# Layer-2 attention with the two halves of the edges on the two halves of the partitions

**Trace summary.** How to read it: one execution, slowest core, us unless ns; L and a number is a source line. 1 busy time by engine, 2 the same in 40 slices (tenths; PEclk the granted TensorE clock), 3 DMA queues, 4 the chain that set the end, 5 groups by cost and what they waited for, 6 DMA issues and landing times.

```text
span 2383.6 us, 31752 instructions
## 1 busy us (share of the span) xinstructions
PE 1840.0 (77%) x7812; PEld 1240.9 (52%) x7812; DVE 1676.0 (70%) x6502; ACT 1075.9 (45%) x2966; POOL 1383.6 (58%) x1389
## 2 busy tenths in 40 slices
PE   2999999994466868277556667999994999869883
PEld 1999898884342322266455553666562222235552
DVE  5644444438867976499788885999893666678773
ACT  0332222221555756155445554666564555524332
POOL 5777777750016777100177760777575777637776
PEclk9765556556777978555578887999996555556555
DMA  5655555536457776144487762433533999823440
GB/s 116 193 165 153 154 158 159 158 100 240 161 195 229 237 205 183 58 150 148 134 229 214 213 194 91 133 131 124 165 108 111 360 347 314 282 66 101 135 132 28
DMA packets 273498, 403.75 MB, mean 169 GB/s; under 512 B 98887, under 2 KB 115424, under 8 KB 273060
## 3 DMA queue, kind: packets, MB, share of 16 engines
q1 hardware_dynamic: 216108, 308.88, 39.6%
q0 software_dynamic: 43904, 76.05, 12.1%
q10 hardware_dynamic: 13304, 16.80, 2.1%
HBM read 223.76 MB, written 185.49 MB: 172 GB/s over the span
## 4 chain that ended last, share of the span: by engine, by line
POOL 17%; DVE 14%; issue 11%; ACT 8%; PE 4%; DMA 3%; POOLq 1%; SPq 0%; ACTq 0%; DVEq 0%
POOL ring L680 9%; POOL big L680 4%; POOL out_dram L686 4%; DVE stats L696 4%; ACT outr L742 4%; DVE G L1215 3%; ACT big L1940 2%; DMA ring<-x_t,idx 2%; DVE z L2010 1%; DVE mv L705 1%; DVE z L1667 1%; ACT big L1948 1%; ACT hT L1926 1%; PE bank L1683 1%; PE bank L1679 1%
## 5 line engine op out<-in xcount | busy, mean ns | idle before, releaser
L680 POOL DMA_INDIRECT ring<-in_x_dram,idx x392 | 378.5, 966 | 136.3 <-issue 118.5
L742 ACT ACTIVATE outr<-z,rn 128x128 f32<-128x128 f32 x784 | 322.6, 483 | 298.9 <-DMA out_dram<-outr,idx 105.5
L680 POOL DMA_INDIRECT ring<-x_t,idx x280 | 267.5, 955 | 303.5 <-SPq L313 208.9
L680 POOL DMA_INDIRECT ring<-hidden_e,idx x196 | 196.5, 1002 | 234.7 <-DVE idx L1541 168.3
L686 POOL DMA_INDIRECT x_t<-outr,idx x196 | 234.3, 1196 | 161.9 <-ACT outr L742 116.1
L686 POOL DMA_INDIRECT out_dram<-outr,idx x196 | 194.6, 993 | 102.6 <-issue 58.2
L2071 PE MATMUL bank<-DB,z 20*128 20x512 f32 x196 | 201.4, 1129 | 22.9 <-DVE outr L1516 8.3
L1683 PEld LDWEIGHTS bank<-W_s,G 65*128 65x128 f32 (+1 forms) x784 | 166.3, 313 | 66.5 <-issue 64.0
L1082 DVE BATCH_NORM_STATS2 stats<-ring 128x6 f32<-128x128 f32 x196 | 42.7, 281 | 217.2 <-DMA ring<-in_x_dram,idx 217.1
L1683 PE MATMUL bank<-W_s,G 65*128 65x128 f32 (+1 forms) x784 | 183.8, 411 | 0.4 <-DVE G L1215 0.4
L1215 DVE TENSOR_TENSOR_SCAN G<-cont,G,bank 128x512 f32<-128x512 uint8 (+1 forms) x144 | 179.5, 1246 | 6.2 <-PE bank L1752 3.7
(11 more groups left out here) (404 smaller groups left out, 4451.2 us busy)
## 6 DMA issues: line engine op xcount, KB each, us to landing
hT<-in_x_dram SPq DMA_DIRECT2D x194, 256.0 KB
x_t<-outr SPq DMA_DIRECT2D x98, 256.0 KB
ring<-x_e SPq DMA_DIRECT2D x98, 256.0 KB
x_t<-xload SPq DMA_DIRECT2D x48, 512.0 KB, 3.1
xsrc_e<-ring SPq DMA_DIRECT2D x49, 256.0 KB, 2.3
xd_e<-ring ACTq DMA_DIRECT2D x49, 256.0 KB
ring<-xsrc_e SPq DMA_DIRECT2D x49, 256.0 KB
x_t<-xT SPq DMA_DIRECT2D x49, 256.0 KB, 4.3
```

Of the source, the lines that this page charges most:

```text
L680: nc.gpsimd.indirect_dma_start(to(c), None, table, bass.IndirectOffsetOnAxis(ap=idx[:, kind, (g + 1) * GT + c:(g + 1) * GT + c + 1].bitcas ...
L742: ins = nc.scalar.activation(to[:, k, :], frm[:, k, :], ACT.Identity, bias=sc[:, k, 1:2], scale=sc[:, k, 0:1])
```

**Old kernel.**

- time, median of 3: 2380.03 us
- profiled execution, its own time / span: 2385.36 us / 2383.6 us
- busy: PE, DVE, ACT, POOL: 77%, 70%, 45%, 58%
- mean granted TensorE clock: 0.694
- softmax in front of stage d: about 975 to 994 us of the span
- stage d: about 994 to 1177 us

**Computes.**

```python
def gat_layer(x, W, attn_l, attn_r, bias, src, dst, num_nodes):
    H, D = attn_l.shape
    feat = (x @ W).reshape(num_nodes, H, D)
    el = jnp.sum(feat * attn_l[None], axis=-1)
    er = jnp.sum(feat * attn_r[None], axis=-1)
    e = jax.nn.leaky_relu(el[src] + er[dst], NEG_SLOPE)
    m = jax.ops.segment_max(e, dst, num_segments=num_nodes)
    ee = jnp.exp(e - m[dst])
    s = jax.ops.segment_sum(ee, dst, num_segments=num_nodes)
    alpha = ee / s[dst]
    msg = feat[src] * alpha[:, :, None]
    rst = jax.ops.segment_sum(msg, dst, num_segments=num_nodes)
    return rst + bias.reshape(1, H, D)
h = gat_layer(x, W1, al1, ar1, b1, src, dst, N_NODES)      # 4 heads of 16
h = jax.nn.elu(h.reshape(N_NODES, -1))
h = gat_layer(h, W2, al2, ar2, b2, src, dst, N_NODES)      # 1 head, 64 in, 128 out
```

**Modification.** Stage d goes by 25 pairs of groups, `j` on partitions 0 to 63 and `25 + j` on partitions 64 to 127 (the last pair has only its first half): one set of transposes and one scan for a pair, then one projection for each group. `W2_s` lies twice, at partitions 0 and 64; the bias moves from its 65th row to a matmul of its own, ones against a row of 512. The carry into the second half is now computed in the second softmax too (`turn < 2`): transposes of half of `ee`, a product `mal`, 100 products summed in PSUM, a row, and a matmul of it against one. The projections use four PSUM banks in place of two. The mask of the upper 64 partitions is shifted by 25 groups in stage b and d, and its rest is loaded in stage e.

```diff
-        W2_s = sb("W2_s", [HF + 1, F])
+        W2_s = sb("W2_s", [P, F])
...
-            (W1x[:, 0:HF], W1), (W2_s[0:HF, :], W2), (W2_s[HF:HF + 1, :], rowof(b2)), (raw, L1W),
+            (W1x[:, 0:HF], W1), (W2_s[0:HF, :], W2), (W2_s[HF:P, :], W2), (raw, L1W),
...
-            if spread is None:
+            if turn < 2:
                 pe.wait_ge(S("sm_exp"), turn + 1)
...
-            if spread is None:
-                pe.wait_ge(S("half_dve"), 1)
+            if turn < 2:
+                pe.wait_ge(S("half_dve"), 2 * turn + 1)
                 for t in range(TA):
-                    nc.tensor.matmul(bank[4][0:nh, 0:HF], mal[:, t, :], feat[:, t, 0:HF], start=t == 0, stop=t == TA - 1)
+                    nc.tensor.matmul(bank[4][0:nh, 0:HF], mal[:, t, 0:nh], feat[:, t, 0:HF], start=t == 0, stop=t == TA - 1)
             pe.wait_ge(S("sm_alpha"), turn + 1)
...
-            if spread is None:
-                v.wait_ge(S("half_pe"), 1)
+            if turn < 2:
+                v.wait_ge(S("half_pe"), 3 * turn + 1)
...
+        def halfmask(w, j):
+            return cont[0:w, EP - EA + j * GE:EP - EA + (j + 1) * GE]
...
+        def unit_group(u):
+            return u // 2 + (u % 2) * GA
+
+        def unit_bank(u):
+            return bank[2 + 2 * (u % 2) + (u // 2) % 2]
+
+        def by_pairs(stage):
+            def pairs(i, j):
+                if j % 2 == 0:
+                    stage((RING * i + j) // 2)
+            return pairs
+
+        def d_vector(v):
+            def weighs(j):
+                need(v, "d_tr", j - 1)
+                for n in range(2 if j < GB else 1):
+                    g = n * GA + j
+                    ins = v.tensor_tensor(msg[:, j % 2, :, n * HF:(n + 1) * HF], feat[:, four(g), 0:HF],
+                                          alpha[:, four(g), 0:1].to_broadcast([P, GT, HF]), ALU.mult)
+                ins.then_inc(S("d_msg"), 1)
+
+            def scan(j):
+                s, w = j % 2, halves(j)
+                need(v, "d_tr", j + 1)
+                need(v, "d_scan", j)
+                need(v, "d_mm", 2 * j - 2)
+                ini = G[0:w, 1 - s, GE - 1:GE] if j else cB
+                v.tensor_tensor_scan(G[0:w, s, :], halfmask(w, j), bank[s][0:w, :], ini, ALU.mult, ALU.add) \
+                    .then_inc(S("d_scan"), 1)
+
+            def residual(i, j):
+                u = RING * i + j
+                count(v, "d_mm", i, j)
+                wait(v, f"d_ld{j}", 16 * (i + 1))
+                count(v, "d_row", i, j, 2)
+                v.tensor_tensor(z[:, j % 2], unit_bank(u)[:].rearrange("p (t f) -> p t f", f=F), rload[:, j], ALU.add) \
+                    .then_inc(S("d_z"), 1)
...
+            pipeline(v, [(0, by_pairs(scan)), (2, norm_rate(v, "d")), (-2, by_pairs(weighs)), (2, norm_shift(v, "d")),
+                         (1, residual), (1, norm_stats(v, "d")), (1, norm_var(v, "d"))])
+
+        def d_tensor(pe):
+            def turn(j):
+                s, w = j % 2, halves(j)
+                need(pe, "d_msg", j + 1)
+                need(pe, "d_scan", j - 1)
+                for c in range(GT):
+                    ins = nc.tensor.transpose(bank[s][0:w, c * P:(c + 1) * P], msg[:, s, c, 0:w], ident[:])
+                ins.then_inc(S("d_tr"), 1)
+
+            def project(i, j):
+                u = RING * i + j
+                at = slice((u % 2) * HF, (u % 2 + 1) * HF)
+                need(pe, "d_scan", u // 2 + 1)
+                need(pe, "d_z", u - 3)
+                nc.tensor.matmul(unit_bank(u)[:], ones[0:1, 0:P], brow, start=True, stop=False)
+                for c in range(GT):
+                    ins = nc.tensor.matmul(unit_bank(u)[:, c * F:(c + 1) * F], G[at, (u // 2) % 2, c * P:(c + 1) * P],
+                                           W2_s[at, :], start=False, stop=c == GT - 1)
+                ins.then_inc(S("d_mm"), 1)
+            wait(pe, "d_ones", 1)
+            pipeline(pe, [(-1, by_pairs(turn)), (0, project)])
...
-            attend_tensor(pe, "d", HF, W2_s, 0)
+            d_tensor(pe)
...
-            attend_vector(v, "d", feat, HF, False)
+            d_vector(v)
```

More of the change, by code:

```diff
@@ L220, in program @@
         spare = ring[:, 3, 1, :, :].rearrange("p t f -> p (t f)")
-        W2d, crow, cB = spare[:, 0:2 * HW], spare[0:HEADS, 2 * HW:2 * HW + P], spare[:, 400:401]
+        W2d, crow, cB = spare[:, 0:2 * HW], spare[0:HEADS, 2 * HW:2 * HW + P], hidt[:, 2:3]
         mal = ring[:, 2, 1, :, :].rearrange("p t f -> p (t f)")[:, 0:TA * HEADS].rearrange("p (t h) -> p t h", h=HEADS)
-        spans = cv[:, 9, 0:TA]
+        spans = cv[:, 9, CH - P:CH - P + TA]
         own2 = big[:, 0:2 * TA * FW].rearrange("p (a t f) -> p a t f", a=2, f=FW)[:, :, :, HF + 1]
@@ L297, in shared @@
                     return "g_" + kind + slot, start
-                start += per * (len(range(int(slot), NG, ways)) if slot else GA if t == "b" else NG)
+                start += per * (len(range(int(slot), NG, ways)) if slot else GA if t == "b" or t == "d" and kind != "mm" and kind in ("msg", "tr", "scan")
+                                 else NG)
         def wait(eng, name, n):
@@ L447, in prep_sync @@
                 k = (EA, EP - EA)[n]
-                sp.dma_start(cont[n * HF:(n + 1) * HF, 0:k], cont_d[0, n * EA:n * EA + k].partition_broadcast(HF)) \
+                sp.dma_start(cont[n * HF:(n + 1) * HF, EP - EA:EP - EA + k], cont_d[0, n * EA:n * EA + k].partition_broadcast(HF)) \
                     .then_inc(S("cont_in"), 16)
@@ L799, in softmax_tensor @@
             ins.then_inc(S("sm_back"), 1)
-            if spread is None:
-                pe.wait_ge(S("half_dve"), 2)
-                nc.tensor.matmul(bank[5][:, 8:9], crow, ones[0:nh, 0:1], start=True, stop=True) \
+            if turn < 2:
+                pe.wait_ge(S("half_dve"), 2 * turn + 2)
+                nc.tensor.matmul(bank[5][:, 8:9], crow[0:nh, :], ones[0:nh, 0:1], start=True, stop=True) \
                     .then_inc(S("half_pe"), 1)
@@ L835, in softmax_vector @@
                                               ALU.mult, ALU.add))
+            if turn == 1:
+                c.do(v.memset(crow, 0.0))
             v.wait_ge(S("sm_lg"), turn + 1)
@@ L871, in softmax_vector @@
             v.sem_inc(S("sm_sum"), 1)
-            if spread is None:
-                v.wait_ge(S("half_pe"), 1)
+            if turn < 2:
+                v.wait_ge(S("half_pe"), 3 * turn + 1)
                 for r in range(2):
                     ins = c.do(v.tensor_tensor(
-                        mal.rearrange("p (q r) h -> p r h q", r=2)[:, r, :, :],
+                        mal.rearrange("p (q r) h -> p r h q", r=2)[:, r, 0:nh, :],
                         bank[7][:, r * nh * QA:(r + 1) * nh * QA].rearrange("p (h q) -> p h q", h=nh),
@@ L895, in softmax_vector @@
             v.sem_inc(S("sm_alpha"), 1)
-            if spread is None:
-                v.wait_ge(S("half_pe"), 2)
-                v.wait_ge(S("b_zero"), 2)
+            if turn < 2:
+                v.wait_ge(S("half_pe"), 3 * turn + 2)
+                if turn == 0:
+                    v.wait_ge(S("b_zero"), 2)
                 c.link(v.tensor_copy(carry[0:nh, 0, 0:1], bank[5][0:nh, 0:1]))
-                c.link(v.scalar_tensor_tensor(crow[:, HF:P].rearrange("p (h d) -> p h d", h=nh),
+                c.link(v.scalar_tensor_tensor(crow[0:nh, HF:P].rearrange("p (h d) -> p h d", h=nh),
                                               bank[4][0:nh, 0:HF].rearrange("p (h d) -> p h d", h=nh), carry[0:nh, 0, 0:1],
@@ L1227, in stage @@
                 count(v, tag + "_tr", i, j)
+                if tag == "e" and RING * i + j == GB:
+                    v.wait_ge(S("cont_in"), 80)
                 if not (isinstance(i, int) and i == 0 and j == 0):
@@ L1294, in scan @@
                 ini = G[0:w, 1 - s, GE - 1:GE] if j else cB
-                v.tensor_tensor_scan(G[0:w, s, :], cont[0:w, j * GE:(j + 1) * GE], bank[s][0:w, :], ini, ALU.mult, ALU.add) \
+                v.tensor_tensor_scan(G[0:w, s, :], halfmask(w, j), bank[s][0:w, :], ini, ALU.mult, ALU.add) \
                     .then_inc(S("b_scan"), 1)
@@ L1613, in c_scalar @@
                 if g == 6:
-                    a.dma_start(cont[:], cont_d[0, :].partition_broadcast(P)).then_inc(S("cont_in"), 16)
+                    a.dma_start(cont[:, 0:EP - EA], cont_d[0, 0:EP - EA].partition_broadcast(P)) \
+                        .then_inc(S("cont_in"), 16)
             a.wait_ge(S("cont_in"), 48)
@@ L1649, in c_sync @@
                 wait(sp, f"c_out{j}", 16 * (BODIES + (j == 0)))
+        def unit_group(u):
[21 more added lines that the diff above has]
+                ini = G[0:w, 1 - s, GE - 1:GE] if j else cB
+                v.tensor_tensor_scan(G[0:w, s, :], halfmask(w, j), bank[s][0:w, :], ini, ALU.mult, ALU.add) \
+                    .then_inc(S("d_scan"), 1)
[6 more added lines that the diff above has]
+                    .then_inc(S("d_z"), 1)
+            c = Chain(v)
```

(26 more changed lines are left out.)

**Effect.** Run time went up by 2.3%.

| | before | after |
|---|---|---|
| time, median | 2380.07 us (8 runs, 2376.68 to 2381.80) | 2434.54 us (8 runs, 2430.86 to 2435.61) |
| ratio | | 1.0228, 95% interval 1.0217 to 1.0240 |
| profiled execution, its own time / span | 2385.36 / 2383.6 us | 2429.43 / 2427.6 us |
| busy: PE, DVE, ACT, POOL | 77%, 70%, 45%, 58% | 80%, 68%, 44%, 57% |
| from the exponential of the second softmax to the first gather of stage e | 986.2 to 1177.1: 190.9 us | 973.3 to 1221.3: 248.0 us |

The account below looks back on a forecast made before the run. The prediction took TensorE at its lower clock to bound stage d after the change: 2380 + 38 (pairs) + 9 (carry) = 2427 us, with a few us back for the clock 2424 us, range 2390 to 2438.

Parts of the forecast that it names:

- The limit moves from VectorE to TensorE, by the bias matmul: Layer-2 stage (stage d): TensorE becomes the limit at 4.3 us a group against 3.53 before, about 38 us more.
- What TensorE pays for a pair: Stage d: transposes 1.04 us, then bias 2.00 and projection 1.8 us for each of two groups, 8.6 us a pair.
- The clock: Stage d: TensorE's granted clock decides, and stays mostly at its lower level, 0.50.
- a few us back: Stage d: a little time at the upper clock, as in the last stage's mean of 0.56, lowers 2427 to 2424 us.
- The carry on the path: Second softmax: 200 small matmuls before the transposes of alpha, some 4 us hidden by VectorE work, add about 9 us.
- The way to the other side: Stage d: clock rises to its upper level, VectorE stays the limit, only the carry is paid: 2359 us; chance of faster 0.11.
- the 30 us of scans are saved: Stage d, upper-clock case: 24 fewer scans of 1.24 us take about 30 us off VectorE's path.

**Why the direction was right and the size short.**

- **The limit moves from VectorE to TensorE, by the bias matmul: right, and the main cause of the 54.5 us.** The forecast was that TensorE would become the limit. It did. The bias used to ride as a 65th row in the projection, for no time of its own (1.92 us a group with it, 2.07 us for the projection of 64 rows without it). As a matmul from one partition, 512 columns wide, it takes 2.00 us of TensorE in each of 49 groups at the lower clock. Two groups went from 7.06 us, set by VectorE, to 9.05 us, set by TensorE, which was busy 149.00 of 149 us. 24.5 pairs x 1.99 is 48.8 us. Without the bias matmul the changed kernel took 2374.2 us instead of 2434.5; with it alone added to the kernel before, it took 2453.4 us instead of 2380.9.
- **What TensorE pays for a pair: right in kind, 0.4 us too low.** The prediction let the next work start 1.8 us after a projection. It was 2.00 us, so a pair cost 9.05 and not 8.6 us, and the term was 48.8 us where 38 stood. A third of this was the reading, for in the last stage of the kernel before it is 1.87 us from the projection at 2253.31 us to the transposes behind it:

```profile
2255.18 1.06 PE L1327 MATMUL bank<-ident,msg 128*128 128x128 f32 x4
```

  Why it was 0.13 us more in stage d, at the same granted clock of 0.50, stays open. That 2424 us was too low by the same 11 us (2434.5) is in part luck: the prediction also took off 3 us for the clock that did not come, and the kernel gained 3 us outside the stretch, which it did not foresee.
- **The clock: the lower level was right, "a few us back" was wrong.** The prediction expected a little of the stage at the upper level. The last stage of the kernel before, with its bias matmul of one row and its projection from 128 rows, had 0.56 in the mean, and the prediction took some of that over, 3 us. Stage d got 0.50 throughout. The stage's matmuls have 1, 64 and 128 rows, and with the bias over 128 rows instead of one the clock was 0.84 and the kernel took 2383.2 us. So the loss needs both: the work added on TensorE, and a shape of it at which the clock stays low. That the one row holds the clock down is not shown: the clock was 0.50 before the change and without the bias matmul as well, with TensorE busy 79% and 78% of the time. The Trainium skill, "TensorE: Matmul & The Clock Gate", section "What's actually happening", says that the default state is throttled and activity releases the throttle. The trace bears it out only in part: TensorE was busy for 149.00 of 149 us and the clock stayed at 0.50, and with the bias over 128 rows it was 0.84 at less busy time (93.48 of 110 us). The measurement decides.
- **The carry on the path: right.** The sum that the second half starts from was forecast to add 9 us in the softmax ahead. Its 200 small matmuls took 12.83 us in front of the transposes of `alpha`, and VectorE idled 8.55 us. With the sum cut to one product the kernel took 2427.9 us, which is 7.4 us less, each measured against the kernel before that ran beside it.
- **The way to the other side, 2359 us at the upper clock: its step "the 30 us of scans are saved" was wrong.** The prediction named, as what could turn its forecast round, a clock at the upper level, with which VectorE would stay the limit and gain 30 us from the scans. Without the bias matmul VectorE was the limit again, and a pair took 6.57 us, not 5.9: every second group lost the scan under which ScalarE took its square root, and VectorE then waited 0.36 us for it, with short gaps behind. (The scan itself, on 128 partitions, cost 1.25 us, as one on 64 did with 1.24 us.) That leaves 12 us of the 30, and the carry takes about 8 of those. Even with no bias matmul at all the kernel was only 0.28% faster than before (2374.2 against 2380.9 us), and with the bias over 128 rows and the clock at 0.84 it was level or just behind (2383.2 us, 0.04% to 0.23% slower): there the clock kept falling back to the lower level, TensorE was then busy all the time, and a pair took 6.83 us in the mean.

The sum in the stretch from the second softmax to the end of stage d: 48.8 us (pairs) and 8.55 us (carry) make 57.4, measured 57.1 us. The whole kernel rose by 54.5 us. The other four runs with pairs, too, rose 2 to 3 us less as a whole than in this stretch, and the one without pairs did not. The traces point to the mask of the edges, of which the change loads only half (1536 in place of 3136 KB) in the stage of gathers ahead: GpSimd's longest wait for ScalarE there was 7.9 and 7.5 us in the two kernels with the whole load and 0.8 to 2.0 us in the five with half of it, and from its first to its last gather that stage took 263.8 and 261.8 us against 254.7 to 256.8 us. The load was not changed alone in any run, and single traces differ by some us, so this is not shown.

**What to carry to other kernels.**

Here a term that rode in a spare row of a matmul was free, and taken out it cost 2.00 us a group for its 512 columns, though it had only one row: before giving up such a row for a better layout, price the new matmul on its engine at the clock that the stage is granted. When an engine's own work is cut in a pipelined loop, look for what another engine did under the cut piece, since that wait comes to light. A sum computed ahead of a stage costs what the other engines' work doesn't hide: of the 12.83 us of the carry 8.55 were left. To let the transposes of `alpha` go first was not tried, and would not take the carry off the path, as the first scan starts from it.

**What the runs showed of the hardware.**

- TensorE busy 170.00 of 170 us (1020 to 1190 us of the changed kernel) held a granted clock of 0.50. Its float32 matmuls there had 1 row (bias), 64 rows (projection) and 128 rows (transposes). With the bias over 128 rows, the rest unchanged, the clock was 0.84 at less busy time, even when 127 of the rows held zeros. These runs show it for this mix; they don't show from how many rows on it happens. With no bias matmul at all the clock was 0.50 as well, with TensorE busy for 86.25 of 110 us, so the lower level does not need a matmul of one row. The windows view of the changed kernel (length, then busy us of PE, PEld, DVE, ACT, POOL, then PEclk, DMA share, GB/s):

```profile
1020.00:1190.00 170.00, 170.00 (x452) 98.49 (x450) 116.04 (x471) 73.57 (x190) 0.00 (x0) 0.50 0.38 115
```

- A matmul over 128 rows cost no more than one over a single row at the same clock: the pair of 512-column matmuls took 2.07 us from 1 row, and 2.07 us from 128 rows (127 of them zeros) in a stretch at 0.50 (timeline and windows view of that kernel below). At the upper level the one over 128 rows took 1.02 us. The Trainium skill, "TensorE: Matmul & The Clock Gate", section "Why this matters for your kernels", says in its line on small K that a single matmul of 32 rows takes the time of one of 128, which these rows agree with, down to one row.

```profile
1082.33 2.07 PE L1724 MATMUL bank<-xlast,ones 128*128 128x512 f32 x2 [1.83 <-DVE G L1691]
```

```profile
1082.30:1084.40 2.10, 2.07 (x3) 0.57 (x3) 2.07 (x9) 1.30 (x4) 0.00 (x0) 0.50 0.19 73
```
